# An involution layer rebuilt: one tap matmul for two channel groups, one image per unit, products woven between taps

## The chip, the cores and the metric

One core of one Trainium2 chip runs the kernel. The metric is the device time of one execution in microseconds. It is given as the median of three runs; the profile comes from one execution.

## The reference, cut to what matters

Two residual layers run on x of 8 images, 256 channels, 64 x 64 pixels, fp32. Layer 0 (group norm, a dynamic 3 x 3 filter, batch norm) is left as it is by the change. Layer 1 is group norm and an involution: from a reduced feature map r (128 channels) each pixel gets 49 weights for each of 16 groups, and those weigh the 7 x 7 neighbourhood of the group's 16 channels.

```python
x = x + _L0_conv_ref(_gn(x), ...)
x = x + _L1_conv_ref(_gn(x), ...)
# _L1_conv_ref
r = relu(batchnorm(einsum('bchw,oc->bohw', x, w1) + b1))
wm = jnp.einsum('bchw,oc->bohw', r, w2) + b2[None, :, None, None]
wm = wm.reshape(b, G, 1, K * K, h, w)
xu = _unfold(x, K).reshape(b, G, GC, K * K, h, w)
out = (wm * xu + eps).sum(axis=3)
```

## The kernel before, in words

The program has three stages with a barrier between them. `layer0` writes y to memory. `layer1_features` reads x and y for each image, forms the sum x1 in SBUF, takes its group statistics, multiplies by w1 and writes r to memory, sorted by the position inside a block. `layer1_involution` does the rest, and is nearly all of what the change rewrites.

The image is cut into blocks of 4 x 6 pixels (`BR, BC`), 176 of them (16 rows of 11, the last column of blocks being cut). The 24 pixels of a block see together a patch of 10 x 12 = 120 pixels. Two groups (a pair, 32 channels) and two images make a unit (`unit(t, p, after)`): 8 pairs by 4 pairs of images, 32 units, each a turn of a loop or unrolled at its ends.

In a unit, PE first runs `taps(u, k)` for the 24 positions k. For each of the two groups three matmuls (high and low parts of w2 and r) put into `aps` (120 x 352: patch pixel by the blocks of both images) the weights of position k, placed where that pixel's 7 x 7 window lies in the patch. This is done by sliding a window over a zero-padded copy of w2 (`w2u`), so each position's matrix is banded. DVE evicts group 0's tile (line 1211), ACT group 1's (line 1109), adding the bias `b2u`, into `cols2[patch pixel, block, group, row, column]`. Between the taps PE transposes the patches of the normalised image `xnq` (line 1260), four at a time, and ACT copies them to `xt` (line 1116). `aps` and `tps` are double-buffered, which sets the waits `a_dve`, `a_act` and `t_copied`.

When all 24 positions are there, `products(u, s, c)` multiplies, for each block, the transposed patch (120 x 32 channels) by its 48 columns of cols2 (line 1291). Four quarters of the image go to the four column groups of the array. Each product has fp32 operands. DVE picks the right group's half and adds it to `res` (lines 1199, 1202, in `add_products`).

The input of the involution is made anew in each unit: SP loads x and y with their halos in quarters (`load_image`, `load_y`), DVE adds them (`add_y`, line 1165), ACT and DVE normalise and spread them into strips of 12 columns (lines 1094, 1180), POOL starts `res` (line 1072). SP's queue holds these loads, the loads of w2 and r, and the stores of the output, in the order of `unit` in the sync block. In the feature stage `POOL` stores r (line 682), ACT scales y (line 697) and evicts r (line 711), and `w2_parts` is written to memory.

## Time and profile before

| | |
|---|---|
| median of 3 runs | 4131.34 us (4129.21 to 4136.98) |
| profiled execution, span from the first to the last instruction | 4127.2 us |
| PE busy | 3466.8 us, 84% |
| PE weight loads busy | 2976.8 us, 72% |
| DVE busy | 2708.1 us, 66% |
| ACT busy | 1653.8 us, 40% |
| POOL busy | 1211.4 us, 29% |
| DMA | 314.56 MB, 76 GB/s over the span |

The profiled execution is known by its span alone; the median of the runs is 4.1 us longer. PE's busy time overlaps from one matmul to the next, so it says that PE has work in flight, not that it is at its peak. The shares are averages over three stages that have different limits; the timeline of one unit tells more.

### The profile page before, as it was taken

Reading aid. Unit: us, or ns where it says so; the run is one execution under the profiler, and the core shown is the slowest. Engines: PE = TensorE matmul, PEld = TensorE weight load, DVE = VectorE, ACT = ScalarE, POOL = GpSimd, SP = SyncE. Lnnn points to the kernel's source line nnn. Section 1 sums busy time; section 2 is a strip of 40 time slices with the busy share of each in tenths; the row PEclk is TensorE's granted clock in tenths of the full one; section 3 lists DMA queues with packets and bytes.
Section 4 is the critical chain, followed back from the end, with each engine's and each line's share of the span. In section 5 each row is a group of like instructions: output and inputs, shape, how many; then the busy total and the mean of one; then the engine's idle time right before and its main releaser. Section 6 shows DMA issues by size and latency. Waiting matters only on the chain. (4 is left out here: it accounts for less than half of the span.)

```text
span 4127.2 us, 100422 instructions
## 1 busy us (share of the span) xinstructions
PE 3466.8 (84%) x38192; PEld 2976.8 (72%) x38192; DVE 2708.1 (66%) x4525; ACT 1653.8 (40%) x2497; POOL 1211.4 (29%) x596
## 2 busy tenths in 40 slices
PE   6999999999999999966657777877877877777877
PEld 5888888888888888853337767766767767776767
DVE  5777777777777777667736556755557655565555
ACT  2121212121121212116646546745646645665645
POOL 3665665656566566640000000000000000000000
PEclk9999999999999999987769899988889888988889
DMA  4020201102020200028852222422224222332222
GB/s 121 19 62 19 62 19 49 32 19 62 19 63 18 59 21 19 21 100 347 331 175 60 73 69 66 120 66 74 63 70 116 63 69 68 100 81 70 67 69 52
DMA packets 135145, 314.56 MB, mean 76 GB/s; under 512 B 27040, under 2 KB 54944, under 8 KB 133536
## 3 DMA queue, kind: packets, MB, share of 16 engines
q1 hardware_dynamic: 115104, 256.94, 22.3%
q10 hardware_dynamic: 18432, 33.56, 2.2%
q0 software_dynamic: 1152, 17.30, 1.0%
q8 instruction: 368, 6.03, 0.7%
q14 instruction: 89, 0.73, 0.1%
HBM read 220.65 MB, written 87.06 MB: 75 GB/s over the span
## 5 line engine op out<-in xcount | busy, mean ns | idle before, releaser
L1274 PE MATMUL aps<-r_hi,w2u 128*120 128x352 f32 x3072 | 949.7, 355 | 216.6 <-issue 133.2
L461 DVE SCALAR_TENSOR_TENSOR prod<-filt,bf,xn 128x512 f32<-128x512 f32 x1024 | 760.9, 749 | 409.9 <-PE filt L523 402.8
L1109 ACT ACTIVATE cols<-aps,b2u 120x352 f32<-120x352 f32 x768 | 686.0, 893 | 806.7 <-PE aps L1274 772.4
L523 PE MATMUL filt<-x_hi,wf_lo 128*128 128x512 f32 x2304 | 908.3, 394 | 0.3 <-issue 0.3
L523 PE MATMUL filt<-x_hi,wf_hi 128*128 128x512 f32 x2304 | 903.6, 392 | 4.1 <-POOL x_lo L219 4.1
L1211 DVE TENSOR_SCALAR cols<-aps,b2u 120x352 f32<-120x352 f32 x768 | 631.4, 837 | 416.0 <-PE aps L1274 411.4
L523 PE MATMUL filt<-x_lo,wf_hi 128*128 128x512 f32 x2304 | 902.7, 392 | 0.0
L1274 PEld LDWEIGHTS aps<-r_hi,w2u 128*120 128x120 f32 x3072 | 566.7, 190 | 255.6 <-issue 173.5
L1072 POOL TENSOR_TENSOR res<-xq,ynu 128x1024 f32<-128x1024 f32 x64 | 122.0, 1906 | 1828.7 <-DMA out<-res 1072.0
L1291 PE MATMUL cps<-cols,xt 120*32 120x48 f32 x22528 | 360.0, 230 | 276.5 <-issue 252.5
L285 ACT ACTIVATE fu_hi<-fused 128x512 fp32r<-128x512 f32 x128 | 81.0, 633 | 1211.4 <-DVE fused L401 1211.4
L1291 PEld LDWEIGHTS cps<-cols,xt 120*32 120x32 f32 x22528 | 327.9, 129 | 312.5 <-issue 287.9
L1274 PE MATMUL aps<-r_lo,w2u 128*120 128x352 f32 x1536 | 512.4, 334 | 0.0
L523 PEld LDWEIGHTS filt<-x_lo,wf_hi 128*128 128x128 f32 x2304 | 433.6, 188 | 98.4
L523 PEld LDWEIGHTS filt<-x_hi,wf_hi 128*128 128x128 f32 x2304 | 433.9, 188 | 97.8 <-issue 4.8
L523 PEld LDWEIGHTS filt<-x_hi,wf_lo 128*128 128x128 f32 x2304 | 434.1, 188 | 91.8
L237 POOL TENSOR_TENSOR sums<-prod 128x1024 f32<-128x1024 f32 x128 | 308.1, 2407 | 469.9 <-DVE prod L461 469.9
L1116 ACT ACTIVATE xt<-tps 120x512 f32<-120x512 f32 x704 | 437.3, 632 | 3.7 <-PE tps L1260 3.4
L1260 PE MATMUL tps<-ident,xnq 128*120 128x128 f32 x2816 | 430.8, 284 | 0.0
L1260 PEld LDWEIGHTS tps<-ident,xnq 128*120 128x120 f32 x2816 | 364.8, 144 | 17.0
L234 POOL TENSOR_TENSOR sums<-prod 128x1024 f32<-128x1024 f32 x128 | 308.2, 2408 | 228.1 <-DVE prod L461 228.1
L1199 DVE SCALAR_TENSOR_TENSOR res<-cps,gsel,res 128x256 f32<-128x256 f32 x256 | 123.5, 482 | 344.3 <-PE cps L1291 344.3
(126 smaller groups left out, 3479.2 us busy)
## 6 DMA issues: line engine op xcount, KB each, us to landing
yq<-y SPq DMA_DIRECT2D x384, 88.0 KB, 2.2
xn<-x SPq DMA_DIRECT2D x32, 1024.0 KB, 12.1
y<-ybuf ACTq DMA_DIRECT2D x128, 256.0 KB, 2.0
ys<-y SPq DMA_DIRECT2D x32, 1024.0 KB, 7.6
xs<-x SPq DMA_DIRECT2D x32, 1024.0 KB, 9.7
out<-res SPq DMA_DIRECT2D x256, 128.0 KB, 2.2
xq<-x SPq DMA_DIRECT2D x128, 176.0 KB, 3.2
xq<-x SPq DMA_DIRECT2D x128, 152.0 KB, 3.1
```

The source lines that it names most:

```text
L234: pool.tensor_tensor(sums[:, t, 0:2, :], prod[:, t, 0:2, :], prod[:, t, 2:4, :], ALU.add).then_inc(pair_sums, 1)
L237: pool.tensor_tensor(sums[:, t, 2:4, :], prod[:, t, 4:6, :], prod[:, t, 6:8, :], ALU.add).then_inc(pair_sums, 1)
L461: dve.scalar_tensor_tensor(prod[:, t, k, :].rearrange("p (h w) -> p h w", w=W), filt[:, (t * K0 + k) % RING, :].rearrange("p (h w) -> p h ...
L523: last = pe.matmul(dst, w(t), v(t), start=(n == 0), stop=(n == len(terms) - 1))
L1072: pool.tensor_tensor(res[:, s, :, :], xq[:, HALO:HALO + QROWS, :], ynu[:, 0:1, 1:2].to_broadcast([P, QROWS, W]), ALU.add).then_inc(res_beg ...
L1109: act.activation(cols2[:, :, 1, k // BC, k % BC], aps[0:PATCH, k % 2, 1, 0:2 * BLK], ACT.Identity, bias=b2u[:, 1, k:k + 1]).then_inc(a_act, 1)
L1116: act.activation(xt[:, s, 4 * g:4 * g + 4, :].rearrange("p n c -> p (n c)"), tps[0:PATCH, n % 2, :], ACT.Identity).then_inc(t_copied, 1)
L1199: dve.scalar_tensor_tensor(dst, src[:, 1], gsel[:, 1:2], dst, op0=ALU.mult, op1=ALU.add).then_inc(c_first, 1)
L1211: dve.tensor_scalar(cols2[:, :, 0, k // BC, k % BC], aps[0:PATCH, k % 2, 0, 0:2 * BLK], b2u[:, 0, k:k + 1], None, ALU.add).then_inc(a_dve, 1)
L1260: last = pe.transpose(tps[0:PATCH, n % 2, P * m:P * m + P], xnq[:, c, BR * r:BR * r + PR, :].rearrange("p r c -> p (r c)"), ident[:, :])
L1274: last = pe.matmul(aps[0:PATCH, k % 2, g, 0:2 * BLK], w2u[:, part, g, at:at + PATCH], r[:, k, :, :].rearrange("p s n -> p (s n)"), start=( ...
L1291: last = pe.matmul(rows_of(n % 2)[PCH * q:PCH * q + PCH, :, :, BC * m:BC * m + width], xt[:, s, c * NBC + m, PCH * q:PCH * q + PCH], cols2 ...
```

## The change

Blocks are now 3 x 8 pixels, 22 rows of 8, again 176 and with 24 positions. A patch is 9 x 14 = 126 pixels. A window of 7 columns and its complement in 14 are both seven wide. So one matmul gives both groups' weights: in a row of the weight matrix w2c holds group 1, group 0, group 1 side by side, seven columns each, and column j's window of 14 of it has group 0 where the pixel's window lies and group 1 in the other seven. Group 1's patches are turned by seven columns to match (`roll` on POOL, into `xr`). The eviction of a tile is done twice, once for each group, with a mask (`msk`) of zeros and ones as its scale and `b2r` as its bias; DVE takes whole columns of three positions at once (`take_band`), ACT one position at a time. The bands lie as [patch pixel, pair parity, group, position, block], so evictions write 176 elements in a row and the products read with a step of 176.

A unit (a slot) is one image and one pair, 64 in all. Each slot does the taps and transposes of its unit and the products of the unit before, in a written order. The loop goes over images 1 to 6 with eight slots in its body; images 0 and 7 are unrolled.

The feature stage normalises x1 itself and writes it to memory as 8 strips of 14 columns by 72 rows with zeros at the edges (`xn_strips`). The involution loads strips in place of making them, and x and y only for `res`, whose start (three operations on POOL) is no longer shared with the strips. w2's parts stay in SBUF (`w2c`). r_lo is split off by POOL instead of DVE.

```diff
-BR, BC = 4, 6
+BR, BC = 3, 8
+    xn_dram = nc.dram_tensor("xn_strips", (B, C, NBC * WIN), F32, kind="Internal").ap()
...
+                pool.memset(xnp[:, :, :, :, :], 0.0).then_inc(xn_zeroed, 1)
+                def store_xn(b, h):
+                    pool.wait_ge(xn_done, b * PIECES + 2 * h + 2 if h else b * PIECES + 3)
+                    for t in range(CT):
+                        pool.dma_start(xn_v[b, t, h], xnp[:, t, :, HX // 2 * h:HX // 2 * h + HX // 2, :]
+                                       .rearrange("p s r w -> p s (r w)")).then_inc(xn_out[h], 16)
...
+                def normalise(b, s, q):
...
+                    for t in range(CT):
+                        for dst, src in strips(b, s, t, q):
+                            last = act.activation(dst, src, ACT.Identity, bias=nrm[:, t, 0:1], scale=rt1[:, t:t + 1])
...
-        cols2 = sb("cols2", [PATCH, 2 * BLK, 2, BR, BC])
+        bands = sb("bands", [PATCH, 2, 2, POS, BLK])
+        BY_DVE, BY_ACT = (0, 2, 4, 6, 7), (1, 3, 5)
...
+            @block.sync
+                def slot(b, p):
...
+                    if not (begins(b) and p < 2):
+                        store(*before(*before(b, p)))
+                    if not (ends(b) and p == PAIRS - 1):
...
+                        positive(sp, t_ready, u * TG)
+                        load_patches(*after(b, p))
+                    load_res(b, p)
+                    if p == PAIRS - 1 and not ends(b):
+                        for j in range(BC):
+                            load_r(b + 1, j)
...
+            @block.gpsimd
+                def roll(b, p):
...
+                    pool.tensor_tensor(dst[:, :, 0:K1], src[:, :, K1:PC], nothing, ALU.add)
+                    pool.tensor_tensor(dst[:, :, K1:PC], src[:, :, 0:K1], nothing, ALU.add).then_inc(rolled, 1)
...
+                def begin(b, p):
...
+                    pool.tensor_tensor(res[:, p % 2, :], res[:, p % 2, :], yn[:, p, 1:2].to_broadcast([P, QROWS * W]),
+                                       ALU.add).then_inc(y_scaled, 1)
...
+                    pool.tensor_tensor(yq[:, :], yq[:, :], yn[:, p, 0:1].to_broadcast([P, QROWS * W]),
+                                       ALU.mult).then_inc(y_scaled, 1)
...
+                    pool.tensor_tensor(res[:, p % 2, :], res[:, p % 2, :], yq[:, :], ALU.add).then_inc(res_begun, 1)
...
+            @block.scalar
+                def take_band(u, p, j, i):
...
+                    for g in range(2):
...
+                        last = act.activation(bands[:, p % 2, g, k, :], tile_of(j)[:, i, :], ACT.Identity,
+                                              bias=b2r[:, p, g, k:k + 1], scale=msk[0:PATCH, g, j:j + 1])
...
+            @block.vector
+                def turn_w2(b, p, h):
...
+                    for part in range(2):
...
+                        last = dve.tensor_copy(w2v[:, part, j0:j0 + BC // 2, W2V_AT:W2V_AT + K1 * PC].rearrange(
+                            "p j (y x) -> p j y x", x=PC), rows)
...
+                def take_band(u, p, j):
...
+                    for g in range(2):
...
+                        last = dve.scalar_tensor_tensor(of_column(bands[:, p % 2, g, :, :], j), tile_of(j), msk[0:PATCH, g, j:j + 1],
+                                                        bias, op0=ALU.mult, op1=ALU.add)
...
+            @block.tensor
+                def taps(b, p, j):
...
+                    for i in range(BR):
+                        at = PC * (BR - 1 - i)
+                        for n, (part, r) in enumerate(((0, r_hi), (0, r_lo), (1, r_hi))):
+                            last = pe.matmul(aps[0:PATCH, j % 2, STEP * i:STEP * i + BLK], w2v[:, part, BC - 1 - j, at:at + PATCH],
+                                             r[:, BC * i + j, :], start=(n == 0), stop=(n == 2))
...
+                def products(b, p, n):
...
+                    for strip in range(NBC):
+                        for q, row in rows:
...
+                            last = pe.matmul(dst[:, :, :, BC * strip:BC * strip + BC],
+                                             xt[:, p % 2, row, strip, :, :].rearrange("q g h -> q (g h)"),
+                                             bands[:, p % 2, :, :, row * NBC + strip].rearrange("q g (i j) -> q g i j", j=BC),
+                                             start=True, stop=True)
...
+                ORDER = (("t", 0), ("x", 0), ("x", 1), ("p", 0), ("t", 1), ("x", 2), ("p", 1), ("t", 2), ("x", 3), ("x", 4), ("t", 3),
+                         ("x", 5), ("p", 2), ("t", 4), ("x", 6), ("p", 3), ("t", 5), ("x", 7), ("x", 8), ("t", 6), ("x", 9),
+                         ("p", 4), ("t", 7), ("x", 10), ("p", 5))
```

How this moves PE's instructions: before, the end of a unit's taps and the start of its products (aps are taps, tps transposes, cps products):

```order
L1274 MATMUL aps<-r_hi,w2u 120x352 x2
L1274 MATMUL aps<-r_lo,w2u 120x352
L1274 MATMUL aps<-r_hi,w2u 120x352
L1260 MATMUL tps<-ident,xnq 120x128 x8
L1291 MATMUL cps<-cols,xt 32x8x6 x40
L1291 MATMUL cps<-cols,xt 32x8x4 x4
L1291 MATMUL cps<-cols,xt 32x8x6 x40
```

Now, on PE in a slot, from one batch of products to the end of the next:

```order
L1307 MATMUL cps<-bands,xt 32x6x8 x32
L59 REGISTER_ALU
L1276 MATMUL aps<-r_hi,w2v 126x176
L1276 MATMUL aps<-r_lo,w2v 126x176
L1276 MATMUL aps<-r_hi,w2v 126x176 x2
L1276 MATMUL aps<-r_lo,w2v 126x176
L1276 MATMUL aps<-r_hi,w2v 126x176 x2
L1276 MATMUL aps<-r_lo,w2v 126x176
L1276 MATMUL aps<-r_hi,w2v 126x176
L59 REGISTER_ALU
L1290 MATMUL tps<-ident,xa 126x128 x2
L1290 MATMUL tps<-ident,xr 126x128 x2
```

The products no longer stand in one block of 352 after the taps, but in batches of at most 32 with taps and transposes between them. On DVE, in a slot, evictions of bands, additions to res and copies of w2 alternate:

```order
L1205 SCALAR_TENSOR_TENSOR bands<-aps,msk,b2r 126x3x176 x2
L1214 REGISTER_ALU
L1219 SCALAR_TENSOR_TENSOR res<-cps,gsel,res 128x192
L1222 SCALAR_TENSOR_TENSOR res<-cps,gsel,res 128x192
L59 ISA
L1196 COPY w2v<-w2c 128x4x98 x2
L1202 REGISTER_ALU
L1205 SCALAR_TENSOR_TENSOR bands<-aps,msk,b2r 126x3x176 x2
```

Before, DVE evicted one tile of 352 per position (line 1211) and made its additions in a block after all of them.

## Rows read from the trace of the kernel before

**Rows 1.** Windows by stage: length, busy by engine, PEclk, DMA share, GB/s

```profile
1833.00:2129.00 296.00, 177.72 (x464) 100.81 (x464) 189.50 (x357) 171.27 (x331) 11.57 (x9) 0.71 0.77 300
2150.00:4127.00 1977.00, 1509.71 (x29952) 1418.57 (x29952) 1176.44 (x2224) 1145.80 (x1691) 120.09 (x63) 0.88 0.29 76
```

**Rows 2.** PE's timeline in one unit: start us, length us, instructions [idle before]

```profile
3018.39 0.64 PE L1274 MATMUL aps<-r_hi,w2u 128*120 128x352 f32 x1 [5.63 <-issue]
...
3020.30 1.91 PE L1260 MATMUL tps<-ident,xnq 128*120 128x128 f32 x8
3021.86 0.53 PE L1274 MATMUL aps<-r_hi,w2u 128*120 128x352 f32 x1
...
3024.05 0.33 PE L1274 MATMUL aps<-r_lo,w2u 128*120 128x352 f32 x1
...
3024.86 0.60 PE L1260 MATMUL tps<-ident,xnq 128*120 128x128 f32 x4
3025.21 0.41 PE L1274 MATMUL aps<-r_hi,w2u 128*120 128x352 f32 x1
...
3055.50 1.71 PE L1291 MATMUL cps<-cols,xt 120*32 120x48 f32 x142 [0.16 <-ACT cols L1109]
...
3062.89 2.73 PE L1291 MATMUL cps<-cols,xt 120*32 120x48 f32 x127 [1.48 <-issue]
3066.65 2.72 PE L1291 MATMUL cps<-cols,xt 120*32 120x48 f32 x128 [1.03 <-issue]
...
3075.08 0.77 PE L1291 MATMUL cps<-cols,xt 120*32 120x48 f32 x53 [1.97 <-issue]
3081.94 0.65 PE L1274 MATMUL aps<-r_hi,w2u 128*120 128x352 f32 x1 [6.09 <-issue]
```

**Rows 3.** DMA queues of the whole program: packets, MB, share of 16 engines

```profile
q10 hardware_dynamic: 18432, 33.56, 2.2%
...
q8 instruction: 368, 6.03, 0.7%
```

**Rows 4.** Windows of the product stretch, columns as in rows 1

```profile
3055.50:3059.00 3.50, 1.71 (x142) 1.57 (x143) 2.20 (x8) 2.88 (x4) 0.00 (x0) 1.00 0.35 90
3059.00:3070.00 11.00, 7.72 (x382) 7.17 (x381) 3.87 (x8) 0.00 (x0) 0.00 (x0) 0.53 0.23 58
```

**Rows 5.** Groups of instructions: busy us, mean ns | idle before and releaser

```profile
L1109 ACT ACTIVATE cols<-aps,b2u 120x352 f32<-120x352 f32 x762 | 680.8, 893 | 801.9 <-PE aps L1274 767.8
L1211 DVE TENSOR_SCALAR cols<-aps,b2u 120x352 f32<-120x352 f32 x763 | 627.2, 837 | 414.8 <-PE aps L1274 410.3
L1116 ACT ACTIVATE xt<-tps 120x512 f32<-120x512 f32 x696 | 432.6, 632 | 3.4 <-PE tps L1260 3.1
...
L1072 POOL TENSOR_TENSOR res<-xq,ynu 128x1024 f32<-128x1024 f32 x63 | 120.1, 1906 | 1816.2 <-DMA out<-res 1072.0 <-DVE xq L1165 744.3
...
L1199 DVE SCALAR_TENSOR_TENSOR res<-cps,gsel,res 128x256 f32<-128x256 f32 x248 | 119.6, 482 | 332.0 <-PE cps L1291 332.0
...
L1187 DVE TENSOR_TENSOR r_lo<-r_lo,r_hi 128x352 fp32r<-128x352 f32 x90 | 48.0, 561 | 18.6 <-ACT r_hi L1101 18.6
...
L1078 POOL MEMSET xnq<- 128x2904 f32 x1 | 2.5, 2522 | 0.0
```

**Rows 6.** Features: one image's window; POOL's timeline; GB/s by 5 us

```profile
1900.50:1932.20 31.70, 21.14 (x56) 11.90 (x56) 22.60 (x42) 20.81 (x41) 0.54 (x1) 0.77 0.85 332
...
1929.80 0.54 POOL L682 DMA_DIRECT2D r<-rb  x1 [31.01 <-ACT rb L711]
...
GB/s 381 409 66 292 416 405 373 422 209 48 402 413 410 381 411 47 306 414 410 368 432 180 67 412 410 406 389 409 19 325 417 409 371 413 386 318 2 0 162 270
```

**Rows 7.** Weight loads of the feature stage's fp32 matmuls of 512 columns, timeline

```profile
1883.25 0.19 PEld L868 LDWEIGHTS rps<-xs,w1s 128*128 128x128 f32 x1 [0.24 <-issue]
```

**Rows 8.** Timelines: two DVE, two ACT instructions back to back

```profile
1774.61 1.48 DVE L461 SCALAR_TENSOR_TENSOR prod<-filt,bf,xn 128x512 f32<-128x512 f32 x2
...
3055.17 1.11 ACT L1116 ACTIVATE xt<-tps 120x512 f32<-120x512 f32 x2
```

More of the change, by code:

```diff
@@ L855, in batch @@
                     pe.wait_ge(norm1, b * 2 + 2)
-                    for p in range(PAIRS):
-                        pe.matmul(cps1[:, 16 + 2 * p:18 + 2 * p], sel[:, p % 4, :], nrm[:, p // 4, 1:3],
-                                  start=True, stop=True)
                     for t in range(CT):
@@ L974, in new_images, with images @@
-        def new_images(after):
-            return after is not None and isinstance(after[1], int) and after[1] == 0
-        def transposes_after(k):
-            return [(s, g) for s, at in enumerate((FIRST_AT, SECOND_AT)) for g in range(TG) if at[g] == k]
+        def images(engine, slot):
+            for p in range(PAIRS):
+                slot(0, p)
+            with engine.Fori(1, B - 1) as b:
+                for p in range(PAIRS):
+                    slot(b, p)
+            for p in range(PAIRS):
+                slot(B - 1, p)
@@ L1055, in _ @@
-                for part in range(1, PARTS):
-                    load_r(0, part)
-                load_image(0, 0, 1)
-                units(sp, unit)
+                sp.wait_ge(zeroed, 3)
+                images(sp, slot)
+                store(B - 1, PAIRS - 2)
+                store(B - 1, PAIRS - 1)
                 for s in range(2):
-                    sp.wait_ge(stored[s], 16 * QUARTERS * UNITS)
+                    sp.wait_ge(stored[s], 16 * QUARTERS * UNITS // 2)
             @block.gpsimd
@@ new lines, in slot @@
+                def slot(b, p):
+                    if p == 0 and not begins(b):
+                        for j in range(LATE, BC):
+                            split_r(b, j)
+                    if not (ends(b) and p == PAIRS - 1):
+                        roll(*after(b, p))
+                    begin(b, p)
+                    if p == PAIRS - 1 and not ends(b):
+                        for j in range(LATE):
+                            split_r(b + 1, j)
+                pool.memset(w2v[:, :, :, :].bitcast(F32), 0.0).then_inc(zeroed, 1)
@@ L1238, in _, with slot @@
-                dve.wait_ge(const_in, 48)
-                dve.wait_ge(pads, 3)
-                norm(0, 0)
-                for h in range(2):
-                    add_y(0, 0, h)
-                normalise_edges(0, 0, (0, 1, 2))
-                for k in range(AHEAD):
-                    split(0, k)
-                units(dve, unit)
+                ORDER = ((0, ()), (None, (0, 1)), (2, (2,)), (4, (3,)), (6, (4,)), (7, (5,)))
+                def slot(b, p):
+                    u = b * PAIRS + p
+                    for j, adds in ORDER:
+                        if j is not None:
+                            if j == 0:
+                                positive(dve, c_ready, u * PG - PG)
+                            take_band(u, p, j)
+                        if not (begins(b) and p == 0):
+                            for n in adds:
+                                add_products(*before(b, p), n)
+                        if j in (4, 7) and not (ends(b) and p == PAIRS - 1):
+                            turn_w2(*after(b, p), (4, 7).index(j))
@@ new lines, in _, with slot @@
+                ORDER = (("t", 0), ("x", 0), ("x", 1), ("p", 0), ("t", 1), ("x", 2), ("p", 1), ("t", 2), ("x", 3), ("x", 4), ("t", 3),
+                         ("x", 5), ("p", 2), ("t", 4), ("x", 6), ("p", 3), ("t", 5), ("x", 7), ("x", 8), ("t", 6), ("x", 9),
+                         ("p", 4), ("t", 7), ("x", 10), ("p", 5))
+                def slot(b, p):
+                    for what, n in ORDER:
+                        if what == "t":
+                            taps(b, p, n)
+                        elif what == "x":
+                            transposes(b, p, n)
+                        elif not (begins(b) and p == 0):
+                            products(*before(b, p), n)
@@ L1317 @@
+                pe.wait_ge(const_in, 16 * 2)
+                images(pe, slot)
+                for n in range(PG):
+                    products(B - 1, PAIRS - 1, n)
 def kernel(**inputs):
```

633 lines of the change are left out of this document (281 added, 352 removed).

## The prediction

> **What bounds the kernel now.** I read the stage table first [rows 1]. The span of 4127.2 us falls into layer 0 (until 1833), the feature stage (296 us, until 2129), 21 us until the first tap matmul at 2150, and 1977 us of involution [rows 1]. Layer 0 keeps its code, so the case lies in the other parts.
>
> The involution has 32 units of two images each. The PE's timeline of one unit [rows 2] shows three stretches in its 63.6 us: 37.1 us of tap matmuls with transposes between them, 20.4 us of products alone, and 6.1 us ("issue") at the loop's edge, in which PE does nothing. In the first, the five tap matmuls of 352 columns from 3024.05 to 3024.86 take 0.81 us, 160 ns each, and the four transposes up to 3025.21 take 0.35 us, 88 ns each. In the second, the passes of the products (an fp32 product is two matmul records) come in bursts of 127 or 128, with a gap put down to "issue" after each; burst to burst it is 3.75 us. 127 matmuls and 127 weight loads are 254 instructions, and the instruction queue moved 6.03 MB in 368 packets, 16 KB each [rows 3], which is 256 instructions of 64 bytes. So the products wait for instructions, at 3.75 us for 256. Inside the first burst a pass takes 1.71 us / 142 = 12 ns; later, at a granted clock of 0.53, 2.72 us / 128 = 21 ns [rows 2, 4]. While PE does products, ACT has nothing to do, and while it does taps, DVE and ACT are busy with one eviction per tile: 837 and 893 ns for 352 elements [rows 5], though a contiguous 512 takes ACT 632 ns. They write every 48th element of cols2; that costs twice the time.
>
> **The feature stage** is near the DMA's limit: from one store of r to the next 31.7 us, in which 10.5 MB move at 332 GB/s [rows 6]; in slices that are full, 402 to 416 GB/s.
>
> **The change, part by part.**
>
> *Features.* Each image now also writes its normalised strips: 256 x 8064 x 4 bytes = 8.26 MB, in runs of 2016 bytes. ACT gets 16 instructions more per image, eight of 1344 elements and eight of 352; by the 864-element row (1.1 us for one of a pair) that is 17.5 us, less 3 for fewer evictions of r, on top of 20.8 us busy in 31.7. That is some 36 us, below the DMA's need: 8.39 MB of loads at 410 GB/s is 20.5 us, r 5.3, and the strips 22.3 at 370 GB/s (the y stores, 1.8 KB a packet, took 2.2% of 16 engines for 33.56 MB [rows 3]): 48.1 us. Bounds: 48.1 with nothing lost, and above it 58, if the idle share of before (6 us) and some 4 us for the single buffer of strips stay. I take 50, nearer to the pure sum, because loads run an image ahead. Seven periods by 18.3: **+128**. POOL's memset of the strips (16128 elements; 2904 took 2.5 us [rows 5]) ends after the first loads: **+6**. The last image has no loads to hide behind: 8 us more of ACT and 10 us more of stores: **+18**. Together +152. The stores of w2 fall away, but were hidden.
>
> *Start of the involution.* One patch load, a roll and a split on POOL in place of x, y, two additions and normalisation: 18 us for 21. **-3**.
>
> *PE in a slot (one image, one pair; 64 of them).* Tap matmuls stay 72 per image and pair, but have 176 columns for 352, since one serves both groups. 352 columns took 160 ns, of which 147 are columns at 2.4 GHz; less 73 it is 87 ns. The transposes, with nearly the same weight load, need 88. So 72 x 88 ns = 6.3 us for 11.5. Transposes: 44, as before, 3.9 us. Products: 176 as before, 352 passes, but their moving operand, contiguous in cols2, is now read out of bands with a step of 176 elements: the price of contiguous evictions. No row shows PE reading so. Bounds: 12 ns a pass (free), and 93 (48 elements by the 1.95 ns that an isolated element costs ACT: 893 less 205, which is what a 512 of 632 ns has over 0.83 a piece, by 352), if nothing overlaps. I take 20, because ACT and DVE show a factor of two for isolated elements and because four column groups do run together: 512 fp32 columns take 0.43 us a pass [rows 7], two cycles a column, so 48 alone would need 40 ns, and the burst needs 12. So 7.0 us. Sum 17.2 us. The instructions, 936 a slot, need 936/256 x 3.75 = 13.7 us, and are now mixed: taps and transposes take 18 and 8 instructions in 0.8 and 0.35 us, and the fetch runs ahead. So the fetch is hidden, as long as PE needs over 14 us.
>
> The SBUF — State Buffer page of the Trainium skill, section "Door 1: The DMA port swizzle", says that accesses that leave a 16-byte line each time pay a penalty. The evictions' rows agree (893 ns against some 500); by it the products get dearer, as taken here; without it the sum is rival 1's 3393. The page Runtime: NRT & Kernel Launch, section "Instruction fetch mechanics", says that the fetch is hidden by the pace of issue; by that the gaps would have another cause and weaving would not close them, which is rival 5 with 3758. The 16 KB packets and the bursts of 127 speak against it.
>
> *The others in a slot.* DVE: ten evictions of 528 by 757 ns (two of 512 back to back: 1.48 us [rows 8]) 7.6 us; twelve additions of 192 by 0.445 (256: 0.48; 64 fewer, and a gap) 5.3; four copies of w2 by 0.55 (352 elements of r_lo: 561) 2.2: 15.1 us. ACT (two of 512 back to back: 1.11 us [rows 8]): 18 evictions of 176, contiguous, 0.20 (back to back) to 0.35: 3.6 to 6.3; 11 of 512, 0.48 to 0.63: 5.3 to 7.0; r 0.6: at most 14. POOL, by 1.9 for 1024 elements: two rolls 1.9, three of 1152 by 2.1, r 1.0: 9.3. The single durations are in [rows 5]. All lie beside PE, DVE with two microseconds to spare. Each tile waits for an eviction two tiles back, some 3 us of PE's time. In the tap stretch of before, work is 144 x 0.16 + 88 x 0.088 = 30.8 us of 37.1; with some 2 for the slow clock at its start (the rows at 3018 and 3020), 2 us per image go in hand-offs. I take 1.3, since the evictions get shorter: **18.5 us a slot**, 1184 in all.
>
> SP's queue: store, patches, res and y in this order; x for res waits for a store just issued (some 3 us until it has landed) and reaches POOL some 8 us into the slot, which needs it by the next: hidden.
>
> *What stays outside the slots.* 6 loop edges (some 30 before) by 6.1: 37. At 7 changes of image r is split late on POOL, 2 us each: 14. At the end the last products at the fetch's pace, 10, and a store, 5: 15. The involution: 1184 + 37 + 14 + 15 = 1250 for 1977: **-727**.
>
> Sum: 4127.2 + 152 - 3 - 727 = 3549. The median of three runs, 4131.34, lies 4.1 above this execution; so 3553.
>
> **Rivals.**
> 1. *Strided reads are free* (12 ns a pass): PE 14.4 us, and DVE at 15.1 is the bound; slot 16, time 3393; at 15.1 with no loss 3335. For it: at two cycles a column fp32 streaming is slow already. Chance 0.20.
> 2. *DVE and the hand-offs bind*: DVE's chain (eviction, addition, its second half, eviction) blocks the two tap tiles; slot 21, 3713. For it: DVE 15.1 of 18.5. Against: PE's order leaves 3 us between uses. Chance 0.12.
> 3. *The clock stays low.* In the product stretch it fell from 1.00 to 0.53 [rows 4], with PE idle a third to half of the time. All at 1.2 GHz: taps 171 ns (318 at the unit's start for 352 columns, less 147), transposes 195, passes 21: 28.4 us. Half of the time: slot 23, 3841. Against it: the gaps go. Chance 0.10, of which 0.02 slower than before.
> 4. *The column groups queue for strided reads, and it is slower.* Place: each product pass. Two groups at a time, 46 ns a pass: products 16.3 us, slot 27.8, time 4150; one at a time, 93 ns: slot 44, 5185. It decides from (4131 - 3553)/64 = 9.0 us more a slot, 45 ns a pass. For it: the isolated elements' rows, and four streams from the same partitions. Against: 12 ns for 48 columns of two cycles (40 ns alone) shows four streams side by side. Chance 0.07.
> 5. *The change does not do what it says*: the products keep their pace wherever they stand, 10.2 us per image (20.4 for two), since a burst of 128 instructions needs 1.9 us of fetch. Slot 17.2 - 7.0 + 10.2 + 1.3 = 21.7, time 3758. Chance 0.04.
>
> **How the numbers follow.** The forecast, 3450 to 3660 with the features' bounds (-14 to +56), has 0.47. The range leaves out rival 4, the worse half of rival 3 and the extreme low: 3330 to 3850. A difference of 0.2%, 8 us, is about what a measurement of this kernel tells from none. Faster by more: all but rival 4 and 0.02 of rival 3, and 0.02 near the crossing: 0.89; same 0.02; slower 0.09.
>
> **What would show it.** Right: first tap near 2300; a slot (eight per image, 148 us and a seam) of 17.5 to 19.5; product passes of 18 to 23 ns in a burst at a granted clock of 1.00; tap matmuls 85 to 95 ns apart; strips stored every 50 us. Wrong: "issue" ahead of products in each burst (rival 5), PE waiting for bands by DVE (rival 2), clock under 0.8 (rival 3), passes at 45 ns and more (rival 4).

## The result, and the profile after

The changed kernel takes 3965.82 us (median of 4 runs, 3943.26 to 3974.8), the kernel before 4132.95 (4 runs). The ratio is 0.9586, with a 95% interval of 0.9567 to 0.9606: 4.1% faster, where the prediction had 14%. The time lies 116 us above the upper end of the range. The profiled execution has a span of 3941.4 us, so the traces below are of a run at the low end. Ratios are taken over executions in the faster of the two states in which a kernel is seen, medians over all, so here and below a ratio can differ a little from the quotient of two medians.

The stages first, by windows (us, busy us of PE, its weight loads, DVE, ACT, POOL, the granted clock, DMA share, GB/s), the answer to [rows 1]:

```profile
1833.00:2282.00 449.00, 176.96 (x336) 80.07 (x336) 195.07 (x335) 278.54 (x397) 49.61 (x43) 0.66 0.86 338
2304.00:3941.00 1637.00, 1507.01 (x29952) 1378.57 (x29952) 966.36 (x1669) 874.01 (x1913) 649.56 (x377) 0.95 0.55 113
```

Layer 0 is as before. The features end at 2281.6, where SP issues the first load of the involution; the prediction said 2281. The first tap matmul starts at 2304.3, predicted 2299. So nearly all of what went wrong lies in the 1637 us after it, for which the prediction had 1250.

PE's timeline at the end of one steady slot (start, length), to be set beside [rows 2]:

```profile
3067.34 1.63 PE L1307 MATMUL cps<-bands,xt 126*32 126x48 f32 x64
3068.90 0.35 PE L1276 MATMUL aps<-r_hi,w2v 128*126 128x176 f32 x1
...
3077.04 0.35 PE L1276 MATMUL aps<-r_hi,w2v 128*126 128x176 f32 x1
...
3078.11 0.38 PE L1290 MATMUL tps<-ident,xa 128*126 128x128 f32 x2
3078.33 0.38 PE L1290 MATMUL tps<-ident,xr 128*126 128x128 f32 x2
3078.64 1.52 PE L1307 MATMUL cps<-bands,xt 126*32 126x48 f32 x32
3080.09 0.35 PE L1276 MATMUL aps<-r_hi,w2v 128*126 128x176 f32 x1
```

and the weight loads of the same nine taps, whose starts are measured where the matmuls' ends are modelled:

```profile
3077.04 0.18 PEld L1276 LDWEIGHTS aps<-r_hi,w2v 128*126 128x126 f32 x1 [0.16 <-issue]
...
3077.91 0.19 PEld L1276 LDWEIGHTS aps<-r_hi,w2v 128*126 128x126 f32 x1
```

The ninth load begins 0.87 us after the first: 109 ns a tap. Two transposes take 0.22 us (3078.11 to 3078.33), 110 ns each. A batch of 64 product passes takes some 1.55 us (3067.34 to the next tap at 3068.90), 24.2 ns a pass; the last batch, where only two of the four column groups have a row left, takes 1.45 us for 32 passes (3078.64 to 3080.09), 45 ns. A slot's work is thus 72 x 0.109 = 7.85, 44 x 0.11 = 4.84, and 5 x 1.55 + 1.45 = 9.2: 21.9 us. Of the 62 intervals between the stores of finished slots, 28 are 22.7 to 22.9 us, and apart from the changes of image all lie between 22.2 and 28.7. In such a slot of 22.8 us the clock is 1.00, and PE waits for nobody: the remaining 0.9 us are switches between kinds of work.

Once an image it is different. SP's, ACT's and PE's timelines at one change of image:

```profile
3089.68 20.25 SPq L1050 DMA_DIRECT2D r_lo<-r  x6
...
3097.65 1.35 PE L1307 MATMUL cps<-bands,xt 126*32 126x48 f32 x50 [3.81 <-issue]
...
3104.26 0.64 ACT L1140 ACTIVATE r_hi<-r_lo 128x528 fp32r<-128x528 f32 x1 [13.51 <-DMA r_lo<-r]
...
3107.00 0.51 PE L1276 MATMUL aps<-r_hi,w2v 128*126 128x176 f32 x1 [8.00 <-ACT bands L1147]
...
3121.68 0.34 PE L1276 MATMUL aps<-r_hi,w2v 128*126 128x176 f32 x1 [4.05 <-issue]
```

SP comes to the loads of r behind patches, x and y, 8.6 us after it began the slot. ACT, in order, stands 13.5 us before its first split of r, with the evictions that PE needs queued behind it. PE loses 3.8 us at the loop's edge, 8.0 us for ACT's band, 4.1 us for instructions, and some 4 us because it restarts at half clock (0.74 granted in the 8 us from 3108). The eight intervals between stores of an image add up to 205.1 us on average, where 8 x 22.8 is 182.4: 22.7 us an image.

The groups of the page (busy us, mean ns, idle before):

```profile
L1276 PE MATMUL aps<-r_hi,w2v 128*126 128x176 f32 x3072 | 650.6, 292 | 138.3 <-ACT bands L1147 62.0
L1307 PE MATMUL cps<-bands,xt 126*32 126x48 f32 x22528 | 615.4, 265 | 35.6 <-issue 35.6
L1205 DVE SCALAR_TENSOR_TENSOR bands<-aps,msk,b2r 126x528 f32<-126x528 f32 x640 | 460.7, 761 | 243.9 <-PE aps L1276 243.9
L1147 ACT ACTIVATE bands<-aps,b2r,msk 126x176 f32<-126x176 f32 x1152 | 501.8, 510 | 286.2 <-PE aps L1276 286.2
```

DVE's eviction is at 0.72 (1.44 us for two) and was predicted at 0.757; DVE and ACT wait for PE, not the other way. PE's idle time for instructions ahead of products, 194 + 50 us before (its groups from 2200 to 4100), is 36.

### The profile page after: what moved, and what is told of

Same layout as the page of the kernel before. It is cut to its first block and busy times, and to the rows that moved or that the text cites. A ratio compares the mean times of both kernels' runs of the same rounds, so it can differ in the third digit from the quotient of the medians.

```text
span 3941.4 us, 93753 instructions
## 1 busy us (share of the span) xinstructions
PE 3463.0 (88%) x38064; PEld 2915.0 (74%) x38064; DVE 2501.1 (63%) x3936; ACT 1490.9 (38%) x2787; POOL 1787.5 (45%) x950
## 5 line engine op out<-in xcount | busy, mean ns | idle before, releaser
L1276 PE MATMUL aps<-r_hi,w2v 128*126 128x176 f32 x3072 | 650.6, 292 | 138.3 <-ACT bands L1147 62.0
L1276 PEld LDWEIGHTS aps<-r_hi,w2v 128*126 128x126 f32 x3072 | 518.3, 196 | 200.8 <-ACT bands L1147 60.0
L1307 PE MATMUL cps<-bands,xt 126*32 126x48 f32 x22528 | 615.4, 265 | 35.6 <-issue 35.6
L1205 DVE SCALAR_TENSOR_TENSOR bands<-aps,msk,b2r 126x528 f32<-126x528 f32 x640 | 460.7, 761 | 243.9 <-PE aps L1276 243.9
L1147 ACT ACTIVATE bands<-aps,b2r,msk 126x176 f32<-126x176 f32 x1152 | 501.8, 510 | 286.2 <-PE aps L1276 286.2
L1307 PEld LDWEIGHTS cps<-bands,xt 126*32 126x32 f32 x22528 | 528.1, 126 | 104.1 <-issue 102.8
L1155 ACT ACTIVATE xt<-tps 126x512 f32<-126x512 f32 x704 | 412.1, 603 | 372.1 <-PE tps L1290 371.3
L1276 PE MATMUL aps<-r_lo,w2v 128*126 128x176 f32 x1536 | 429.6, 280 | 2.0 <-issue 2.0
L242 POOL TENSOR_TENSOR sums<-sums 128x1024 f32<-128x1024 f32 x128 | 308.4, 2409 | 10.0
L1276 PEld LDWEIGHTS aps<-r_lo,w2v 128*126 128x126 f32 x1536 | 302.0, 197 | 0.0
## 6 DMA issues: line engine op xcount, KB each, us to landing
xn_strips<-xnp POOLq DMA_DIRECT2D x32, 2016.0 KB, 18.9
```

Of the source, the lines that this page charges most:

```text
L242: pool.tensor_tensor(sums[:, t, 0:2, :], sums[:, t, 0:2, :], sums[:, t, 2:4, :], ALU.add).then_inc(pool_sums, 1)
L1147: last = act.activation(bands[:, p % 2, g, k, :], tile_of(j)[:, i, :], ACT.Identity, bias=b2r[:, p, g, k:k + 1], scale=msk[0:PATCH, g, j:j ...
L1155: act.activation(xt[:, p % 2, 2 * m:2 * m + 2, :, :, :].rearrange("q c s g h -> q g (c s) h"), tps[0:PATCH, (TG * p + m) % 2, :].rearrange ...
L1205: last = dve.scalar_tensor_tensor(of_column(bands[:, p % 2, g, :, :], j), tile_of(j), msk[0:PATCH, g, j:j + 1], bias, op0=ALU.mult, op1=AL ...
L1276: last = pe.matmul(aps[0:PATCH, j % 2, STEP * i:STEP * i + BLK], w2v[:, part, BC - 1 - j, at:at + PATCH], r[:, BC * i + j, :], start=(n == ...
L1307: last = pe.matmul(dst[:, :, :, BC * strip:BC * strip + BC], xt[:, p % 2, row, strip, :, :].rearrange("q g h -> q (g h)"), bands[:, p % 2, ...
```

## The experiments

Each was timed beside the kernel before; ratios are to it, and the changed kernel's is 0.9586. "Undo" and "do" mean edits of the changed kernel.

**What a product pass costs.** `e1`, contiguous reads:

```diff
-  bands[:, p % 2, :, :, row * NBC + strip].rearrange("q g (i j) -> q g i j", j=BC)
+  bands[:, p % 2, :, :, :].rearrange("q g k n -> q (g k n)")[:, 2 * POS * (row * NBC + strip):2 * POS * (row * NBC + strip + 1)].rearrange("q (g i j) -> q g i j", g=2, j=BC)
```

> Leaves out: the products read 48 contiguous numbers of bands in place of their own 48, which lie 704 bytes apart, so they multiply by the wrong band values. Everything else, the evictions that write bands too, is as in the changed kernel. Theory A (the price of a product pass is its strided moving operand): the batch of 64 passes falls from 1.49-1.56 us (24.2 ns a pass) to about 0.8 us (12 ns, as before the change), the last batch with two column groups from 1.46 us to under 0.6 us; a slot falls by 352 x 12 ns = 4.3 us and more, from 22.9 to about 18.5, the whole to about 3966 - 64 x 4.4 = 3680 us. Theory B (a pass is bound by its weight load or by instruction supply, not by what it reads): batches and total as now, 3966 within 10 us. Theory C (reads are the price, but DVE and hand-offs bind next): batches as in A but a slot of 20 or more, total 3780 or above.

Measured: 3833.69 us, ratio 0.9317 (0.9289 to 0.9344). Two product batches of its timeline:

```profile
3009.77 0.89 PE L1307 MATMUL cps<-bands,xt 126*32 126x48 f32 x64
3010.59 0.35 PE L1276 MATMUL aps<-r_hi,w2v 128*126 128x176 f32 x1
...
3018.64 0.87 PE L1307 MATMUL cps<-bands,xt 126*32 126x48 f32 x32
3019.45 0.35 PE L1276 MATMUL aps<-r_hi,w2v 128*126 128x176 f32 x1
```

The next tap starts 0.82 us after the batch of 64 does: 12.8 ns a pass, so the stride costs 11.4 ns, and theory B falls. The batch of 32 on two groups also takes 0.81 us, so the column groups run side by side and each sets its own pace: 0.82 us / 16 = 51 ns a pass contiguous, 1.45 us / 16 = 91 ns strided (each group has 16 passes in either batch). PE's work in a slot, switches included, falls by 4.3 us from 22.8 to 18.5, but the intervals between stores only to 18.9 to 25.4 (changes of image apart), and of 275 us (64 x 4.3) some 110 come out by the ratios. PE now waits 90 + 22 us for ACT's and DVE's bands and 105 us for instructions (60 and 58 in the changed kernel). That is theory C, with the fetch and the hand-offs together as what binds next.

`e4` pays at the other end: bands by block, [g, block, position].

```diff
-  bands = sb("bands", [PATCH, 2, 2, POS, BLK])
+  bands = sb("bands", [PATCH, 2, 2, BLK, POS])
```

> bands is laid out block first, the 24 positions of a block side by side, so a product pass reads two runs of 24 contiguous numbers and the evictions write single numbers 96 bytes apart. Same results. Theory A (reads are the price, an eviction writes at any stride at its present time): as the run with contiguous reads, slot about 18.5, total about 3680. Theory B (an eviction with isolated writes costs 1.9 ns a number as PE's isolated reads do): DVE's eviction of 528 goes from 0.72 to about 1.1 us, 10 of them a slot, ACT's of 176 from 0.45 to 0.5: DVE's slot goes to about 18-19 us, total 3680 to 3760. Theory C (strided reads are not the price): 3966 or slower.

Measured: 4025.91 us, ratio 0.9804 (0.977 to 0.9837): slower than the changed kernel. Its groups, from 3000 to 3900:

```profile
L1205 DVE SCALAR_TENSOR_TENSOR bands<-aps,msk,b2r 126x528 f32<-126x528 f32 x344 | 487.1, 1527 | 119.9 <-PE aps L1276 119.8
L1147 ACT ACTIVATE bands<-aps,b2r,msk 126x176 f32<-126x176 f32 x624 | 363.6, 765 | 122.2 <-PE aps L1276 122.2
```

A batch of 64 passes, which now reads runs of 24 numbers, takes 0.82 us as in `e1`, so here too, in a kernel that leaves nothing out, the pass costs 12.8 ns. But DVE's eviction of 528 isolated numbers is twice as long (1527 ns for 761), worse than theory B's 1.1 us, and the total is none of the three theories': it is 2.2% above the changed kernel. So of these two layouts the change has the better: it costs PE 4.3 us a slot and spares DVE 7.7.

**Why a tap costs 109 ns.** `e2` varies the weight columns (and where they begin) of two taps in three, and the weight columns of some transposes; `e9` varies the weight columns or the moving columns of the same taps. Both edits in one, shortened (`wide` and `cols` go by column j of the block; the taps no longer add up):

```diff
-  last = pe.matmul(aps[0:PATCH, ...BLK], w2v[:, part, BC - 1 - j, at:at + PATCH], r[:, BC * i + j, :], ...)
+  last = pe.matmul(aps[0:wide, ...cols], w2v[:, part, BC - 1 - j, at:at + wide], r[:, BC * i + j, 0:cols], ...)
```

> Leaves out: tap matmuls write over each other in place of adding up, and the second and third of each three take fewer or more weight columns by column j of the block: j 0 and 6: 126 (6 starts at a multiple of 64 bytes), 1: 120, 2: 124, 3: 125, 4 and 7: 128 (7 at a multiple of 64 bytes), 5: 96; transposes of groups 3, 5, 6, 7, 8 take 120, 128, 124, 96, 125 columns. Theory A (the width decides: 120 columns cost 88 ns, 126 cost 110 ns): the nine taps of j=1 take about 1.00 - 6 x 0.022 = 0.87 us and those of j=0, 6 stay at 1.0; the four transposes of group 3 take 0.35 us against 0.44. Whether 128 is at 88 or 110 tells if it is the number or a multiple of 4 or 8. Theory B (the address decides: weights that begin at odd multiples of 8 bytes): j=6 and 7 at 0.87, j=1 as j=0. Theory C (a constant of the sequence, whatever width and address): all at 1.0 us.

> Leaves out: tap matmuls write over each other in place of adding up, and the second and third of each three are smaller by column j of the block: j 0 to 3 stream 176, 128, 88 and 44 columns past 126 weight columns; j 4 to 7 stream 176 columns past 126, 96, 64 and 32 weight columns. Theory A (a tap of 176 columns is held by its weight load, some 48 ns + 0.5 ns a weight column, as 96, 120, 126 and 128 columns gave 96, 107, 109 and 112 ns in the run e2): j 0 to 3 all stay at 109 ns a tap whatever streams; j 5 at 96, j 6 at 80, j 7 at 73 ns, where the 176 columns themselves begin to hold. Theory B (streaming sets part of it): 44 columns come at 80 ns or less, and j 6 and 7 stay above 90.

Measured: 3925.47 and 3907.53 us, one execution each. In `e2` a group of three taps, one of 126 and two of another width, takes 0.33 us for 124 to 126, 0.32 for 120, 0.335 for 128 and 0.28 for 96, wherever the weights begin: 110, 105, 112 and 85 ns for the odd ones. So the address does not matter (theory B), and the width does, though without the jump between 120 and 126 that theory A had. The transposes stay at 110 ns from 96 to 128 weight columns. `e9`, weight loads of taps with 44 moving columns, then with 96, 64 and 32 weight columns:

```profile
3048.89 0.30 PEld L1278 LDWEIGHTS aps<-r_hi,w2v 128*126 128x126 f32 x2
...
3049.22 0.30 PEld L1278 LDWEIGHTS aps<-r_hi,w2v 128*126 128x126 f32 x2
...
3055.15 0.28 PEld L1278 LDWEIGHTS aps<-r_hi,w2v 128*96 128x96 f32 x2
...
3055.43 0.28 PEld L1278 LDWEIGHTS aps<-r_hi,w2v 128*96 128x96 f32 x2
...
3056.84 0.27 PEld L1278 LDWEIGHTS aps<-r_hi,w2v 128*64 128x64 f32 x2
...
3057.12 0.27 PEld L1278 LDWEIGHTS aps<-r_hi,w2v 128*64 128x64 f32 x2
...
3059.84 0.27 PEld L1278 LDWEIGHTS aps<-r_hi,w2v 128*32 128x32 f32 x2
...
3060.11 0.27 PEld L1278 LDWEIGHTS aps<-r_hi,w2v 128*32 128x32 f32 x2
```

With 44 columns to stream the triple still takes 0.33 us: streaming is not what holds a tap. With 96, 64 and 32 weight columns it takes 0.28, 0.28 and 0.27, so the odd taps 85, 85 and 80 ns. A tap costs the larger of two things: the weight load, 109 ns at 126 columns and 0.87 ns a column by these widths, and the 176 moving columns with 12 ns around them, 85. Theory A stands in that the weight load holds the tap. Its formula, 48 ns + 0.5 ns a column, falls: it rested on 96 ns for 96 columns in `e2`, where the trace shows 85. The section "LDWEIGHTS (loading the stationary operand)" of the Trainium skill's page TensorE: Matmul & The Clock Gate gives columns / 1.2, 105 ns for 126; the trace agrees within 4 ns. The transposes do not follow their weights: 128 fp32 columns at two cycles each ([rows 7]) are 107 ns, which would explain their 110 at every width; no run here varied their moving columns, so that stays a reading.

**Is it the weaving?** `e7`: all products last. DVE's order is changed to match, with its additions behind all evictions.

```diff
-  ORDER = (("t", 0), ("x", 0), ("x", 1), ("p", 0), ("t", 1), ("x", 2), ("p", 1), ...
+  ORDER = (("t", 0), ("x", 0), ("x", 1), ("t", 1), ("x", 2), ... ("t", 7), ("x", 10), ("p", 0), ... ("p", 5))
```

> The weaving undone in the changed kernel: PE's order in a slot is all taps and transposes, then the six batches of products; DVE adds after its evictions. Theory A (weaving pays by hiding the fetch): the last 4 batches, 480 instructions or more, come at 3.75 us for 256 instead of 3.0, an issue gap of 1.5 to 2.5 us appears in each slot, total +60 to +160 us. Theory B (at 24 ns a pass the products are themselves nearly as slow as the fetch, so weaving is worth little): +0 to +40 us. Theory C (a product stretch lets the clock fall as before the change, 0.53): slot above 27 us, total +250 us or more.

Measured: 4186.54 us, ratio 1.0139 (1.0119 to 1.0159), 230 us above the changed kernel by the ratios and 1.4% slower than the kernel before. PE's waits in it:

```profile
PE aps L1276 <- ACT bands L1147: 251.0, 149, 17.1
PE cps L1307 <- DVE res L1222: 41.7, 33, 2.9
PE aps L1276 <- issue: 18.4, 5, 3.9
PE cps L1307 <- issue: 16.4, 28, 1.4
```

and the window of one of its tap stretches, columns as in [rows 1]:

```profile
3001.50:3018.00 16.50, 12.81 (x104) 11.93 (x102) 5.84 (x10) 13.50 (x30) 7.66 (x6) 0.94 0.65 121
```

All three theories miss the size or the cause. "Issue" is 35 us, less than the 58 of the changed kernel, and 224 passes ran without a gap in 5.79 us, so it is not the fetch. Without products between them, taps reach the eviction of the tile two back too early, 251 us in all, and products wait for DVE's additions. It is ACT's work that does not fit: it is busy for 13.5 us in a tap stretch in which PE's own work is 72 x 0.109 + 44 x 0.11 = 12.7, and for 0.6 us in the 10.7 us after it. Undoing the weaving costs more than the whole change gains, so without it the other parts were worth nothing; what it covers is the hand-over of tiles, by spreading ACT's and DVE's work over the slot. What the other parts bring by themselves, no run shows.

**The change of image.** `e3` moves SP's loads of r:

```diff
+  last = p == PAIRS - 1 and not ends(b)
+  if last:
+      for j in range(2):
+          load_r(b + 1, j)
...
   load_patches(*after(b, p))
+  if last:
+      for j in range(2, 4):
+          load_r(b + 1, j)
   load_res(b, p)
-  if p == PAIRS - 1 and not ends(b):
-      for j in range(BC):
+  if last:
+      for j in range(4, BC):
           load_r(b + 1, j)
```

> SP issues the loads of r for the next image in the last slot at three places ahead of where it does now: columns 0 and 1 before the patches, 2 and 3 before res, 4 to 7 after it. Theory A (the change of image waits for r because SP reaches its loads 8 us late, behind res and y): the wait of ACT r_hi on the DMA (90 us in all) and PE's on bands (62 us) nearly go, and the restart at half clock with them: 7 x 9 to 13 us, total 3966 - 65 to 90 = about 3890. Theory B (the loads are bound by the taps of the last slot, or the loop edge of 4 us and the clock hold the rest): less than 20 us saved, total 3946 or above. Theory C (patches or res arrive late in its place): waits on xb or res grow, no gain or slower.

Measured: 3893.88 us, ratio 0.9457 (0.9443 to 0.9471), 53 us less. Its waits from 2320 to 3800:

```profile
ACT r_hi L1147 <- DMA r_lo<-r: 56.2, 14, 6.9
...
PE tps L1297 <- ACT xt L1162: 33.5, 7, 5.2
PE aps L1283 <- DVE w2v L1203: 24.7, 6, 4.5
```

The wait of 60 us for ACT's bands is gone; the late-r theory holds, with 53 us for the 65 to 90 expected, since PE then waits for xt behind ACT's split and for w2v. DVE's copy of w2 in turn waits for POOL. In the changed kernel's trace:

```profile
3072.96 0.63 DVE L1196 CAST w2v<-w2c 128x392 fp32r<-128x392 f32 x2
...
3080.34 2.66 POOL L1107 TENSOR_TENSOR res<-res,yq 128x1152 f32<-128x1152 f32 x1
3080.99 2.51 DVE L1196 CAST w2v<-w2c 128x392 fp32r<-128x392 f32 x2
```

Two copies take 0.63 us while POOL is idle and 2.51 when they meet its addition, and the first of them is not over before POOL's instruction is. In `e3` such a pair takes 3.36 us at a change of image. The image's intervals add up to 198 us for 205.

`e5` stores r so that a column is one run of 2112 bytes, `e6` adds `e3` and POOL's earlier split, `e8` also writes the loop over images out.

```diff
-  act.activation(rb[:, BC * i:BC * i + BC, r0:r1, :]...
+  act.activation(rb[:, i:POS:BR, r0:r1, :]...
-  r[:, BC * i + j, :]
+  r[:, BR * j + i, :]
```

```diff
-  slot(0, p) ... with engine.Fori(1, B - 1) as b: ... slot(b, p) ... slot(B - 1, p)
+  for b in range(B):
+      for p in range(PAIRS): slot(b, p)
```

> r is stored column by column of the block (position 3j+i for 8i+j), so each load of a column is 128 runs of 2112 bytes in place of 384 of 704. Nothing else moves. Theory A (at the change of image the DMA, near its limit at 150 to 190 GB/s with runs of 704 bytes, and SP's issues of 1.9 us are what r waits for): issue under 1 us, landing under 8 us for 10.8, ACT's wait for r falls from 90 to under 60 us, the eighth interval between stores from 39.3 to 35, total 3949 - 20 to 40. Theory B (the place in SP's queue decides, not the size of the runs): within 10 us of the changed kernel, ratio to before within 0.003 of 0.9586.

> r by column as in the run e5, and SP's loads of r ahead of patches and res as in the run e3 (which gave a ratio of 0.9457); POOL splits columns 0 and 1 ahead of its additions for res. Theory A: PE's waits for xt (34 us) and w2v (25 us) of e3 nearly go, the intervals at a change fall from 27 + 31 to about 24 + 27, total a further 35 to 55 us below e3, ratio 0.932 to 0.937. Theory B (what is left at a change is the loop's edge and the clock): ratio 0.943 or above.

> The kernel of e6 without the loop over images: all 64 slots are written out. Theory A (one edge of the loop costs PE 4 us where it shows): 20 to 28 us less than e6. Theory B (the edge is hidden behind r and the hand-overs, or the straight code has its own fetch gaps): within 8 us of e6.

Measured: ratios 0.967 (0.9636 to 0.9705), 0.9476 (0.9439 to 0.9513), 0.9417 (0.9397 to 0.9436). Longer runs alone gave nothing: the intervals at the changes are 34.8 to 39.8 us (35.6 to 39.4 in the changed kernel), and the wait for r stays at 91.6. By the ratio `e5` is even 0.8% slower than the changed kernel, which theory B did not have either; the profiled spans are alike (3944.4 and 3941.4), and the cause is open. In `e6` PE's wait for w2v went (24.7 to 3.5), that for xt stayed (31), and the total is `e3`'s (theory B). Against `e6` the straight code is unclear: by the ratios it is 24 us less, which is theory A's size, but the two intervals all but touch, and the profiled spans are 3886.1 and 3888.8 us. PE's "issue" in it is 43 us for 39: the gaps left the edge and came back elsewhere.

**A layout between the two.** `e10` puts the three rows inside, [g, column, block, row]: PE reads runs of 12 bytes, DVE still writes contiguously. `e11` is that in the kernel of `e8`.

```diff
-  bands = sb("bands", [PATCH, 2, 2, POS, BLK])
+  bands = sb("bands", [PATCH, 2, 2, BC, BLK, BR])
-  pe.matmul(dst[:, :, :, BC * strip:BC * strip + BC], ...
+  pe.matmul(dst[:, :, BC * strip:BC * strip + BC, :], ..., bands[:, p % 2, :, :, row * NBC + strip, :], ...
```

> bands is laid out column of the block, block, row inside: the three positions 3 rows apart of one column are side by side. A product pass reads 16 runs of 3 numbers (12 bytes) for 48 single ones, DVE's evictions write contiguously and read PSUM by threes, ACT's write one number in three. Theory A (PE pays for each run, as the contiguous reads' 12.8 ns and the single ones' 24.2 suggest): 13 to 16 ns a pass, the batch of 64 in 0.85 to 1.0 us; DVE's evictions at 0.72 to 0.8 as now, ACT's of 176 up to 0.77: slot 20 to 21, total 3949 - 64 x 2 to 3 = 3760 to 3830, and the e1 run's 3834 about. Theory B (a run of 3 costs PE as much as three single reads, or its scattered writes to PSUM do): 24 ns a pass, total 3949 or above. Theory C (DVE's read of PSUM by threes doubles its eviction): DVE 22 us a slot, total above 4000.

> The layout of e10 in the kernel of e8 (r by column and early, no loop over images), which gave a ratio of 0.9417. Theory A: as e10's gain over the changed kernel, on top: ratio 0.895 to 0.915, about 3700 to 3780 us, faster than both kernels. Theory B of e10: 0.94 or above.

Measured: 3874.16 us, ratio 0.9426 (0.9385 to 0.9467), and 3813.73, ratio 0.927 (0.9245 to 0.9296). `e10`'s product batch and evictions:

```profile
3015.28 1.03 PE L1307 MATMUL cps<-bands,xt 126*32 126x48 f32 x64
3016.24 0.35 PE L1276 MATMUL aps<-r_hi,w2v 128*126 128x176 f32 x1
...
L1147 ACT ACTIVATE bands<-aps,b2r,msk 126x176 f32<-126x176 f32 x619 | 298.0, 588 | 129.1 <-PE aps L1276 129.1
L1205 DVE SCALAR_TENSOR_TENSOR bands<-aps,msk,b2r 126x528 f32<-126x528 f32 x346 | 248.9, 761 | 170.5 <-PE aps L1276 170.5
```

The batch takes 0.96 us, 15.0 ns a pass, and DVE's eviction stays at 761 ns though it reads PSUM by threes. The section "Door 1: The DMA port swizzle" of the Trainium skill's page SBUF — State Buffer names lines of 16 bytes, with a penalty for each access that goes to a new one; by the trace, three of four numbers of such a line bring nearly the whole gain. The pass is theory A's, the total is above its range: PE saves 3.5 us a slot, 220 us, and by the ratios 66 come out; as in `e1`, waits take back more than half. `e11` is faster than both kernels, by 3.3% than the changed one, though not by what its theory A asked.

**What holds e11 back.** `e12` is `e11` with most of the loads of x and y for res left out, and every instruction kept.

```diff
-  sp.dma_start(res[..., p % 2, 0:n1 - n0], x_v[b, p, :, n0:n1])
+  sp.dma_start(res[..., p % 2, 0:128], x_v[b, p, :, n0:n0 + 128])
```

> The kernel of e11, with a part left out: of x for res and of y only the first 128 pixels of each quarter are loaded, so that most of the sum's first two terms is missing. Some 0.95 of 2.6 MB that a slot moves go away; every instruction and wait stays. In e11 PE's gaps put down to issue were 54.7 + 25.7 + 10.8 = 91 us over 1480 us, after the weaving and the layout took the other costs away. Theory A (instruction packets wait behind the data in the 16 DMA engines): these gaps fall under 50 us, and the waits for r shrink; ratio to before 0.927 - 0.012 or more. Theory B (the queue's own pace, 3.75 us for 256, and the jump of a straight code decide): gaps of 75 to 110 us as now, ratio 0.920 to 0.930.

Measured: 3683.25 us, ratio 0.8937 (0.8914 to 0.8961). PE's waits for instructions in `e11`, then in `e12`, 2320 to 3800:

```profile
PE cps L1317 <- issue: 54.7, 28, 6.0
...
PE aps L1286 <- issue: 25.7, 9, 5.9
...
PE tps L1300 <- issue: 10.8, 7, 2.8
```

```profile
ACT r_hi L1150 <- DMA r_lo<-r: 21.4, 7, 4.1
...
PE cps L1317 <- issue: 16.3, 11, 2.9
...
PE aps L1286 <- issue: 8.9, 5, 2.5
```

The gaps fall from 91 to 25 us, and of the intervals between stores, which lay between 19.8 and 29.2, 39 of 62 are now at most 20.2 us. Instruction packets and data share the 16 DMA engines (the queues' shares in [rows 3] are of the same 16), and with less data the instructions come in time; whether they meet in the engines or behind them, no run separates. This is theory A, with 137 us by the ratios for the 50 it asked: 66 us are the gaps, 17 less waiting for xt as r comes sooner (4.6 us to landing for 10.5), and some 56 are PE's own busy time, since with fewer gaps the granted clock is 0.98 for 0.94.

## Why the prediction was wrong

The direction, the sum for the features (+152 said, 2281 against 2281.6), the clock in the slots, DVE (15.1 said, 15.2 busy in a slot) and POOL (9.3 said; 9.1 in a slot without r, 10.1 with it) were right. That the features came within 1 us is in part luck: stores of r came 52.4 us apart in the steady part for the 50 taken, the last two only 49 and 34.8, the first 17 us later than before for 6, the end 13 for 18. So is DVE's sum: a slot's four copies of w2 take 3.2 us for 2.2, held up by POOL, and evictions and additions less than said. The slot and the change of image were not right:

| term | predicted | measured |
|---|---|---|
| 72 taps | 88 ns, 6.3 us | 109 ns, 7.85 us |
| 44 transposes | 88 ns, 3.9 us | 110 ns, 4.84 us |
| 352 product passes | 20 ns, 7.0 us | 24.2 and 45 ns, 9.2 us |
| hand-offs | 1.3 us | 0.9 us |
| slot | 18.5 us, x 64 = 1184 | 22.8 us, x 64 = 1459 |
| edges, changes of image, end | 66 us | 178 us |
| involution | 1250 us | 1637 us |

The 387 us are 275 from the slot and 112 from outside it. The steps that failed:

1. **"less 73 it is 87 ns. The transposes, with nearly the same weight load, need 88."** The subtraction gives the price of a tap whose streaming is what holds it, and `e9` found that, 85 ns. But once the columns were halved the weight load was longer than the stream, and I had no measured load. I took the transposes as a second witness, and misread them: from PE's starts of rows 3024.86 to 3025.21. The loads' own timeline of the kernel before says otherwise:

```profile
3023.02 0.79 PEld L1260 LDWEIGHTS tps<-ident,xnq 128*120 128x120 f32 x7
3023.78 0.18 PEld L1274 LDWEIGHTS aps<-r_hi,w2u 128*120 128x120 f32 x1
...
3024.70 0.51 PEld L1260 LDWEIGHTS tps<-ident,xnq 128*120 128x120 f32 x4
3025.19 0.18 PEld L1274 LDWEIGHTS aps<-r_hi,w2u 128*120 128x120 f32 x1
```

   Seven transposes take 0.76 us, 109 ns each, and the four that I had read as 0.35 us take 0.49 from their first load to the next tap's: the first of them was loaded behind a tap that still streamed, so its PE row starts late. Cost: 1.55 + 0.95 us a slot, 160 us. The Trainium skill's rule for weight loads, cited above, would have said 105 ns for a tap, and I did not weigh it.
2. **"I take 20."** The mechanism was right: isolated numbers are read at little more than half the speed (91 ns for 51 in one group), and four column groups run side by side; one group's 91 ns a pass is near the upper bound of 93. But then four groups give 93 / 4 = 23, which follows from the two things I had written, and the last batch with two groups takes as long as one with four. Cost: 2.2 us a slot, 141 us; the better hand-offs gave 26 back.
3. **"At 7 changes of image r is split late on POOL, 2 us each".** The seven changes and loop edges had 37 + 14 us and take 7 x 22.7 = 159. SP's queue was looked at for res, which was hidden as said (POOL waits 0.3 us for x), and not for the eight loads of r behind it; ACT's place in the chain, with evictions queued behind a wait for DMA, was not looked at. `e3` shows what SP's order alone costs: 53 us.
4. **The range.** The bounds of 12 and 93 ns a pass were written down, and then the forecast, 3450 to 3660, names only those of the features; beyond them it leaves 1.4 us a slot below and 0.8 above, where the slot came out 4.3 above. Three terms of PE's sum erred in the same direction.

The rivals: rival 1 (free reads) is refuted by 24.2 against 12.8 ns. Rival 2 is not what happened, as DVE waits for PE, though `e1` and `e7` show the hand-offs close behind. Rival 3: the clock in a slot without gaps is 1.00, and lower behind a gap (0.74 in the 8 us from 3108); over the involution it is 0.95. Rival 4 is refuted: the groups do not queue, a batch with two of them takes as long as one with four, and the 45 ns a pass of the last batch are half of one group's 91. Rival 5: the gaps ahead of products went, from 194 + 50 to 36 us. The fetch was nearly hidden as forecast, but that is not what weaving was worth: in `e7` it stayed hidden, and 230 us were lost to hand-overs. The section "Instruction fetch mechanics" of the Trainium skill's page Runtime: NRT & Kernel Launch, by which the pace of issue hides the fetch, does not fit these traces: PE's gaps for instructions ahead of products and taps are 244 + 133 us before, 58 in the changed kernel, and 91 in `e11` against 25 in `e12`, with the same instructions and less data.

## What to carry to other kernels

A tap matmul here costs the longer of its weight load and its stream, so before you halve the columns, read the weight load's own starts over a run of equal instructions, away from a boundary with longer ones. An access pattern has a price at both ends: write it once per number that each end touches, try a layout that gives each end a run of a few numbers, and expect the next bound to take part of the gain. Ask of every engine that works in order what stands behind its wait for a DMA, above all where one iteration in eight does something more.

## What the runs showed that I had not expected

- Data traffic slows the supply of instructions: with 0.9 of 2.8 MB a slot left out (147.5 MB in 52 slots, 110.9 in 57), PE's gaps for instructions fell from 91 to 25 us and the whole by 137 us, with the same instructions. PE then ran most slots in 20.0 us.
- POOL holds up DVE: in the changed kernel two copies of w2 took 0.62 or 0.63 us each of the 50 times that POOL did nothing meanwhile, and up to 4.4 us (median 2.4) the 75 times that it did. The eviction pair at 3078.31, which reads PSUM, kept its 1.44 us though POOL was busy throughout.
- The bursts of 256 instructions in 3.75 us are no fixed pace of products: in `e7` 448 came in 5.79 us, 12.9 ns each for 14.6, without a gap. Whether they were fetched faster or had been fetched ahead during a wait, no row shows.
- Isolated writes cost DVE more than isolated reads cost PE: 1527 for 761 ns, 0.8 us for 528 numbers, where PE pays 40 ns for 48 in each of four groups at a time.
- Three contiguous numbers of four bytes are nearly as good as 48: 15.0, 12.8 and 24.2 ns a pass. Part of the 2.2 ns between them may be the scattered writes to PSUM; no run tells these apart.
